# Router work of two token groups spread over two slots of each shared pass, with eight instead of nine shared tiles ahead of the routed experts

## The chip, the cores and the metric

The kernel runs on one core of a Trainium2 chip. The metric is device time in microseconds, as the median of several runs. Beside it stands one execution that was profiled; its trace has the spans, the waits and the granted clock of TensorE that are read below. Engines are called PE (TensorE, matmuls), ACT (ScalarE), DVE (VectorE), POOL (GpSimd) and SP (SyncE); PEld is PE's weight load.

## The reference, cut to what matters

One transformer layer over 2 x 1024 tokens of width 512: causal attention of 16 heads, then a mixture of 64 experts of which each token takes 6, at most 128 tokens an expert, plus a shared expert over all tokens.

```python
x = x + ga * attention(layernorm(x) * (1 + ca) + sa)
h = layernorm(x) * (1 + cb) + sb                       # the kernel's h2
scores = softmax(h @ gate_w.T)                         # 64 logits a token
topk_w, topk_idx = top_k(scores, 6)
pos = place of (token, expert) in that expert's list   # a running count over all tokens
# a token whose pos is 128 or more is dropped by that expert
y = sum over the 6 experts e of topk_w * (silu(h @ w_gate[e]) * (h @ w_up[e])) @ w_down[e]
y = y + (silu(h @ sh_gate.T) * (h @ sh_up.T)) @ sh_down.T
x = x + gb * y
```

An expert needs its list of tokens, so no routed expert can start before the router has placed all 2048 tokens. The shared expert needs only h.

## The kernel before, in words

Tokens go in 16 tiles of 128, four tiles to a group, so there are four groups 0 to 3. The attention comes first. The router's work for groups 0 and 1 lies beside the last attention round and behind it. That of groups 2 and 3 lies between the first **shared items**.

An item is one tile of the shared expert or one routed expert. The shared expert is split in two halves of 352 columns, so a shared item is two **passes**; a routed item is one. The order of items is a list: FIRST shared items, then the 64 routed experts with some shared items spread between them, then the shared items that are left. Every engine runs through the same passes n = 0, 1, 2, ... in its own program, and they meet at semaphores.

- PE, pass n (L1116): gate half `half(n, 0)`; transpose of the previous pass's hidden rows `turn_hidden(n - 1)`, which waits for DVE's `gu` of pass n-1; where the pass is an item's last, `turn_rows` of the next item; up half `half(n, 1)`; `down(n - 1)`, which waits for `gt_out`; then the router pieces that WITH_PASS names for this pass: `th` (transposes of h2), `lg` (logits), `pos` (running counts, waits for `pick_ready`).
- ACT, pass n (L1288): silu of the gate half, the rounded copy of the hidden rows, the copy of the next item's rows, then `after_pass(n)`: `deviation` (a square root), `exp_logits`, or `keep_h` (four copies out of PSUM). Silu, square root and exponential each need another function table.
- DVE, pass n (L1716): `rest_of_hidden(n - 1)`, which gives `gt_out`; `weigh(n - 2)`; `rest_of_rows` of the next item, which in the second pass of an item (odd n here) waits for that pass's up half; `gu` of pass n, which waits for silu and up half; then `after_pass(n)`.

The router's steps on DVE for a group of four tiles: `normalize` (one tile a call, gives h2), `pick` in five parts 0 to 4 (maximum and subtraction; softmax; the top 8 and their indices; one-hot rows; sums of them), `count` and `place` (slot numbers). `count` and `place` of a group are followed by `scatter` on POOL: 24 indirect transfers into a slot list in DRAM. After the fourth scatter SP loads the list, DVE turns it into indices in `take_slots` (L1718, in pass 2*FIRST-1), and POOL gathers the experts' rows from h2 with them (L529). POOL's order is set by SCATTER_AT and ROUTED_AT: at which item it issues which scatter, and at which item it waits for the indices.

`stage_after` (L1549) is what DVE does between attention and the first pass. It ends with `add(3, 3)`, and PE's first `turn_rows` (L1115) waits for that. `rest_of_shared(1)` (L1401) makes the low parts of the second half's shared weights, for which pass 1's gate half waits.

Of the kernel before, what the change touches and what calls it, by code (L numbers as in the profile page):

```python
# [33 lines left out]
KD = D // P  # L34
# [5 lines left out]
GT = 4  # L40
# [42 lines left out]
def build(nc, x, wqkv, bqkv, wo, bo, gatew, wgu, wd, shgu, shd, c, wmod, out):  # L83
# [11 lines left out]
    with ExitStack() as ctx:  # L95
# [265 lines left out]
        XB = 6  # L361
        AB = 4
        NI = E + NT
        FIRST, LAST = 9, 2
        BETWEEN = NT - FIRST - LAST
        order = [("shared", t) for t in range(FIRST)]
        for e in range(E):
# [6 lines left out]
        def item(m):  # L374
            return order[m]
# [71 lines left out]
        def four(kind, it):  # L447
            return [(kind, it, n) for n in range(4)]

        AFTER = [("pos", 0, 0), ("lg", 1, 0), *four("op", 2), *four("op", 3), ("pos", 1, 0)]  # L450
        AFTER_BANKS = (5, 4, 7, 0, 1, 2, 3, 5, 7, 0, 6)
        WITH_PASS = {2: [*four("th", 2), ("lg", 2, 0)], 5: [("pos", 2, 0)], 7: [*four("th", 3), ("lg", 3, 0)],
                     10: [("pos", 3, 0)]}
        WITH_BANKS = (5, 7, 4)
        SCATTER_AT = {0: 1, 2: 2, 4: 3}
        ROUTED_AT = 7
        bank_of, one_before, in_bank = {}, {}, {}
        in_order = [BESIDE[u] for u in sorted(BESIDE)] + AFTER + [key for n in sorted(WITH_PASS) for key in WITH_PASS[n]]
        for n, key in enumerate(in_order):
# [114 lines left out]
        def next_item(n):  # L574

            if n < 0:
                return 0
            return passes[n][0] + 1 if last_unit[passes[n][0]] == n and passes[n][0] + 1 < NI else None
# [9 lines left out]
        with nc.Block() as block:  # L588
# [548 lines left out]
            def _(act):  # L1137
# [40 lines left out]
                def keep_h(it, k):  # L1178
                    if it:
                        act.wait_ge(lg_mm, it)  # L1180
                    act.wait_ge(h2t_mm, it * KD + k + 1)
                    nc.scalar.copy(h2T[:, k, :], psum[:, bank_of["th", it, k], :]).then_inc(h2t_out, 1)

                def deviation(it):
                    act.wait_ge(l2_var, it + 1)
                    nc.scalar.activation(std3[it % 2], var3[it % 2], ACT.Sqrt).then_inc(l2_std, 1)

                def exp_logits(it):
                    act.wait_ge(r_sub, it + 1)
                    nc.scalar.activation(lexp[:, :, :], lsub[:, :, :], ACT.Exp).then_inc(r_exp, 1)  # L1190
# [20 lines left out]
                def after_pass(n):  # L1211

                    if n == 0:
                        deviation(3)
                    elif n in (2, 7):
                        for k in range(KD):
                            keep_h(2 if n == 2 else 3, k)
                    elif n in (3, 8):
                        exp_logits(2 if n == 3 else 3)

                def step(g, b, last):
                    it = g * B + b
# [87 lines left out]
            def _(dve):  # L1310
# [104 lines left out]
                def add(it, t):  # L1415
                    row, u = xs[it % 2][:, t, :], it % 2
                    dve.wait_ge(x3_in[u], (it // 2 + 1) * 16)
                    dve.wait_ge(y_mm, it * GT + t + 1)
                    nc.vector.tensor_tensor(row, row, psum[:, bank_of["op", it, t], :], ALU.add).then_inc(x1_done, 1)
                    wait_alone(dve, x1_done, it * GT + t + 1)  # L1420
                    moment(nc.vector.bn_stats(stats3[:, t, :], row))
                    if t < GT - 1:
                        return
                    wait_alone(dve, l2_v, l2[0])
                    for q in range(GT):
                        moment(nc.vector.bn_aggr(mv3[u][:, q, :], stats3[:, q, :]))
                    dve.wait_ge(l2_v, l2[0])
                    nc.vector.tensor_scalar(var3[u], mv3[u][:, :, 1], EPS, None, ALU.add).then_inc(l2_var, 1)
# [57 lines left out]
                def count(it):  # L1486

                    dve.wait_ge(pick_ready, it + 1)
                    if it >= 2:
                        dve.wait_ge(placed[it % 2], it // 2 * GT * TOPK * 16)  # L1490
                    then(nc.vector.tensor_reduce(gsum[:, :], picked[:, :, :].rearrange("p t e -> p e t"), AX_X,
                                                 ALU.add))
                    then(nc.vector.tensor_tensor(carry[:, :], carry[:, :], gsum[:, :], ALU.add))
                    dve.wait_ge(pos_mm, it + 1)
                    then(nc.vector.tensor_copy(carry_bf[:, :], carry[:, :]))
                    for t in range(GT):
                        i_ = nc.vector.tensor_tensor(
                            hot_pos[:, t], hot[:, t],
                            psum[:, bank_of["pos", it, 0], t * E:(t + 1) * E].rearrange("p (o e) -> p o e", o=1)
                            .broadcast_to([P, TOPK, E]), ALU.mult)  # L1500
                    i_.then_inc(pos_read, 1)
# [47 lines left out]
                def stage_after():  # L1549
                    count(0)  # L1550
                    place(0)
                    add(2, 0)
                    pick(1, [0])
                    add(2, 1)
                    pick(1, [1, 2])
                    add(2, 2)
                    pick(1, [3])
                    add(2, 3)
                    pick(1, [4])
                    rest_of_shared(0)  # L1560
                    add(3, 0)
                    add(3, 1)
                    add(3, 2)
                    count(1)
                    place(1)
                    add(3, 3)

                def after_pass(n):

                    if n == 0:  # L1570
                        rest_of_shared(1)
                        normalize(2, 0)
                    elif n == 1:
                        for t in range(1, GT):
                            normalize(2, t)
                    elif n == 2:
                        pick(2, [0])
                    elif n == 3:
                        pick(2, [1, 2])
                        normalize(3, 0)  # L1580
                    elif n == 4:
                        pick(2, [3, 4])
                    elif n == 5:
                        count(2)
                        place(2)
                    elif n == 6:
                        for t in range(1, GT):
                            normalize(3, t)
                    elif n == 7:
                        pick(3, [0])  # L1590
                    elif n == 8:
                        pick(3, [1, 2])
                    elif n == 9:
                        pick(3, [3, 4])
                    elif n == 10:
                        count(3)
                        place(3)

                def step(g, b, last):
# [55 lines left out]
                def rest_of_rows(m):  # L1655
                    if m is None or item(m)[0] == "routed":
                        return
                    dve.wait_ge(xt_out, m + 1)
                    if shared_before(m):
                        dve.wait_ge(u_mm, last_unit[shared_item[shared_before(m) - 1]] + 1)  # L1660
                    nc.vector.tensor_tensor(xeT_parts[1][:, :, :].rearrange("p k c -> p (k c)"), psum[:, 0, :],
                                            xeT_parts[0][:, :, :].rearrange("p k c -> p (k c)").bitcast(F32),
                                            ALU.subtract).then_inc(xt_lo, 1)
# [52 lines left out]
                for n, (m, q) in enumerate(passes):  # L1716
                    kind, e = item(m)
                    if n == 2 * FIRST - 1:  # L1718
                        take_slots()
                    rest_of_hidden(n - 1)  # L1720
                    weigh(n - 2)
                    rest_of_rows(next_item(n))
                    dve.wait_ge(silu_done, n + 1)
                    dve.wait_ge(u_mm, n + 1)
                    wait_for(dve, gt_mm, n - 1)
                    nc.vector.tensor_tensor(gu[n % 2], sil[n % 2], psum[:, 3, 0:F], ALU.mult).then_inc(gu_out, 1)
                    if kind == "routed":
                        dve.wait_ge(wd_hi, e + 1)
                        for rows, ks in FULL_AND_REST:
                            i_ = nc.vector.tensor_tensor(wd_parts[e % 2][1][0:rows, ks, :],  # L1730
                                                         wd_of(wbuf[e % WB])[0:rows, ks, :],
                                                         wd_parts[e % 2][0][0:rows, ks, :].bitcast(F32), ALU.subtract)
                        i_.then_inc(wd_lo, 1)
                    after_pass(n)
# [43 lines left out]
```

## Time and profile before

| | us |
|---|---|
| runs, median of 3 (lowest to highest) | 1443.17 (1441.28 to 1443.3) |
| the profiled execution, its own time | 1439.88 |
| its span, first to last instruction | 1438.0 |
| PE busy over the span | 1355.2 (94%) |
| DVE busy | 839.3 (58%) |
| ACT busy | 597.9 (42%) |

The span is the part of the time in which instructions run; 1.88 us of the profiled execution lie around it. The profiled execution is 3.3 us below the median of the runs. A share of busy time is a mean over stages: attention to about 650 us, the front shared passes from 689 to 849 us, and the routed experts behind them.

### The profile page before, as it was taken

The page shows a single profiled execution, that of the slowest core. Times are in us where ns is not written, and L with a number is a line of the kernel's source. Part 1 is how long each engine was busy: PE and PEld are TensorE (multiplying, and loading weights), DVE is VectorE, ACT ScalarE, POOL GpSimd, SP SyncE. Part 2 cuts the span into 40 slices and gives each one's busy share as a digit, 9 for nine tenths or more (in the row PEclk, how much of TensorE's full clock was granted, in tenths as well). Part 3 has the DMA queues.
Part 4 walks back from the last instruction along what each step waited for, and adds up shares of the span by engine and source line. Part 5 has one row for each costly group of instructions (what it writes and reads, how often), then busy time and mean ns, then how long its engine had stood idle before and what let it go on. Part 6 is the DMA issues. An engine that isn't in the chain of part 4 may idle for free.

```text
span 1438.0 us, 25274 instructions
## 1 busy us (share of the span) xinstructions
PE 1355.2 (94%) x8816; PEld 952.6 (66%) x8816; DVE 839.3 (58%) x1672; ACT 597.9 (42%) x1304; POOL 388.6 (27%) x364
## 2 busy tenths in 40 slices
PE   6999989998999998889698899999999999999997
PEld 3456555665666665464588887777777777777786
DVE  3556556565656565688555426656655655664662
ACT  2356656564656573542222123334433334333331
POOL 0120202010111170006826543233332233333331
PEclk9999999999999999999799999999999999999999
DMA  8672505150514295416221459989989999999952
GB/s 328 154 215 75 115 22 115 42 119 18 118 56 100 69 180 183 160 60 226 71 48 31 143 124 340 342 252 353 355 265 331 345 286 324 343 306 299 338 121 33
DMA packets 85927, 266.26 MB, mean 185 GB/s; under 512 B 14688, under 2 KB 15072, under 8 KB 76256
## 3 DMA queue, kind: packets, MB, share of 16 engines
q1 hardware_dynamic: 38352, 172.98, 36.4%
q0 software_dynamic: 24016, 47.55, 15.7%
q10 hardware_dynamic: 23424, 43.98, 9.1%
q8 instruction: 78, 1.28, 0.4%
q14 instruction: 57, 0.47, 0.1%
HBM read 191.97 MB, written 41.58 MB: 162 GB/s over the span
## 4 chain that ended last, share of the span: by engine, by line
PE 85%; DVE 7%; issue 4%; ACT 2%; DMA 1%; POOL 0%; DVEq 0%; SPq 0%; ACTq 0%; POOLq 0%
PE psum L1068 21%; PE psum L1108 14%; PE psum L884 12%; PE psum L1073 8%; PE psum L911 8%; PE psum L899 6%; PE psum L924 5%; PE psum L1057 2%; PE psum L974 2%; PE psum L1087 2%; DVE arena2b L1380 1%; PE psum L988 1%; PE psum L901 1%; PE psum L831 1%; PE psum L932 1%
## 5 line engine op out<-in xcount | busy, mean ns | idle before, releaser
L1068 PE MATMUL psum<-wbuf,arena 128*128 128x352 f32 x1024 | 324.0, 459 | 0.0
L1380 DVE TENSOR_REDUCE arena2b<-psum 128x1 f32<-128x128 f32 (+7 forms) x256 | 192.0, 753 | 146.0 <-PE psum L901 143.4
L1068 PEld LDWEIGHTS psum<-wbuf,arena 128*128 128x128 f32 x1024 | 189.1, 190 | 87.3
L1169 ACT ACTIVATE arena2b<-psum,arena2b 128x128 f32<-128x128 f32 (+7 forms) x256 | 189.8, 742 | 128.6 <-DVE arena2b L1380 123.8
L1292 ACT ACTIVATE arena<-psum 128x352 f32<-128x352 f32 x96 | 44.5, 463 | 416.0 <-PE psum L1068 256.4
L1672 DVE TENSOR_TENSOR guT_lo<-psum,guT_hi 128x256 fp32r<-128x256 f32 x192 | 59.3, 350 | 260.5 <-ACT guT_hi L1284 260.1
L816 POOL DMA_INDIRECT out<-arena,slot_tok x64 | 104.8, 1637 | 328.5 <-DMA out<-arena,slot_tok 247.1
L884 PE MATMUL psum<-hT,wg 128*128 128x512 f32 x384 | 184.5, 609 | 1.9 <-ACT arena2a L304 1.9
L911 PE MATMUL psum<-ident,arena2b 128*128 128x128 f32 x1152 | 176.0, 279 | 7.0 <-DVE arena2b L330 4.7
L899 PE MATMUL psum<-ks,qs 128*128 128x512 f32 (+3 forms) x384 | 150.9, 452 | 13.6 <-issue 7.8
L330 ACT COPY arena2b<-psum 128x512 f32<-128x512 f32 (+2 forms) x192 | 101.7, 530 | 101.5 <-PE psum L911 100.7
L911 PEld LDWEIGHTS psum<-ident,arena2b 128*128 128x128 f32 x1152 | 125.0, 142 | 14.7 <-DVE arena2b L330 7.4
L338 POOL CAST arena2a<-arena2a 128x512 fp32r<-128x512 f32 x28 | 17.1, 610 | 403.4 <-ACT arena2a L304 335.2
L1304 ACT CAST wd_hi<-wbuf 128x1024 fp32r<-128x1024 f32 (+1 forms) x128 | 100.4, 832 | 49.4 <-issue 49.4
L1730 DVE TENSOR_TENSOR wd_lo<-wbuf,wd_hi 128x1024 fp32r<-128x1024 f32 (+1 forms) x128 | 116.5, 952 | 3.9 <-ACT wd_hi L1304 2.8
L776 POOL DMA_INDIRECT slot_dram<-entry,dest_u x96 | 102.5, 1067 | 54.4 <-issue 28.0
L884 PEld LDWEIGHTS psum<-hT,wg 128*128 128x128 f32 x384 | 68.2, 196 | 56.8 <-issue 53.1
L899 PEld LDWEIGHTS psum<-ks,qs 128*128 128x128 f32 x384 | 64.3, 191 | 60.4 <-issue 48.9
L330 DVE COPY arena2b<-psum 128x128 f32<-128x128 f32 (+3 forms) x192 | 92.4, 481 | 11.0 <-PE psum L911 10.8
L1073 PE MATMUL psum<-sh_hi,xeT_hi 128*128 128x352 f32 x256 | 89.0, 348 | 6.9 <-issue 5.5
L1108 PE MATMUL psum<-wd_hi,guT_hi 128*128 128x512 f32 (+1 forms) x192 | 91.8, 478 | 0.0
L1694 DVE SCALAR_TENSOR_TENSOR arena<-psum,arena,rowsB 128x512 f32<-128x512 f32 x128 | 89.3, 737 | 0.0
(161 smaller groups left out, 2156.2 us busy)
## 6 DMA issues: line engine op xcount, KB each, us to landing
wbuf<-wgu SPq DMA_DIRECT2D x64, 1408.0 KB, 8.8
wbuf<-wd ACTq DMA_DIRECT2D x61, 512.0 KB, 5.6
qs<-arena2a SPq DMA_DIRECT2D x124, 128.0 KB, 2.4
ks<-arena2a SPq DMA_DIRECT2D x124, 128.0 KB, 2.4
wbuf<-wd ACTq DMA_DIRECT2D x61, 192.0 KB, 9.1
wm<-wmod SPq DMA_DIRECT2D x6, 1024.0 KB, 13.9
xs<-x SPq DMA_DIRECT2D x4, 1024.0 KB, 12.6
out<-boga POOLq DMA_DIRECT2D x32, 128.0 KB, 11.2
```

What stands on the lines that cost most here:

```text
L330: ins = nc.scalar.copy(dst, src) if mine == 0 else nc.vector.tensor_copy(dst, src)
L776: pool.indirect_dma_start(out=slot_dram, out_offset=bass.IndirectOffsetOnAxis(ap=dest_u[it % 2][:, t, k:k + 1], axis=0), in_=entry[it % 2] ...
L816: pool.indirect_dma_start(out=out, out_offset=bass.IndirectOffsetOnAxis(ap=slot_tok[:, t:t + 1], axis=0), in_=dsc[m % AB], in_offset=None, ...
L884: last = nc.tensor.matmul(psum[:, p_bank(r, p), :], wg[:, k * 3 + part, :], hT[:, k, b * S + n * GN:b * S + (n + 1) * GN], start=(k == 0), ...
L899: nc.tensor.matmul(s[:, a:e], qs[b][:, h, i * P:(i + 1) * P], ks[b][:, h, a:e], start=True, stop=(e < w))
L911: last = nc.tensor.transpose(psum[:, BANKS[m % 2], (j - j0) * P:(j - j0 + 1) * P], prob[:, n % 4, j * P:(j + 1) * P], ident[:, :])
L1068: last = nc.tensor.matmul(psum[:, 2 + up, 0:F], xeT[m % 2][:, k, :], gu_of(wbuf[e % WB])[:, k, cols], start=(k == 0), stop=(k == KD - 1))
L1073: last = nc.tensor.matmul(psum[:, 2 + up, 0:F], xeT_parts[x][:, k, :], gu_of(sh_parts[q][w])[:, k, cols], start=(k == 0 and (x, w) == PROD ...
L1108: last = nc.tensor.matmul(psum[:, d_bank(m), :], guT_parts[n % 2][x][0:w, k, :], parts[y][0:w, k, :], start=(q == 0 and k == 0 and (x, y) ...
L1169: nc.scalar.activation(prob[:, n % 4, 0:w], s_bank(n)[:, 0:w], ACT.Exp, bias=low[:, i % 2, h:h + 1], scale=-1.0, accum_out=den[:, i % 2, h ...
L1380: nc.vector.tensor_reduce(low[:, i % 2, h:h + 1], s_bank(n)[:, 0:(i + 1) * P], AX_X, ALU.min)\
L1730: i_ = nc.vector.tensor_tensor(wd_parts[e % 2][1][0:rows, ks, :], wd_of(wbuf[e % WB])[0:rows, ks, :], wd_parts[e % 2][0][0:rows, ks, :].bi ...
```

## The change

FIRST goes from 9 to 8, so 16 instead of 18 shared passes stand ahead of the routed experts, and six instead of five shared items between them. The router work of groups 2 and 3 moves forward: on PE from passes 2, 5, 7 and 10 to passes 0, 2, 4 and 6; on DVE into `after_pass` and a new function `in_pass(n)`, which stands ahead of pass n's `gu`; on ACT the second square root goes from pass 0 to pass 1, where the exponential of group 2 follows it. In `stage_after`, `count(1)` and `place(1)` go between the additions of group 3, and PE's `pos` of group 1 goes ahead of two of that group's projections. POOL takes the scatters at items 0, 1 and 3 and the indices at item 5.

```diff
@@ -361,7 +361,7 @@
         XB = 6
         AB = 4
         NI = E + NT
-        FIRST, LAST = 9, 2
+        FIRST, LAST = 8, 2
         BETWEEN = NT - FIRST - LAST
         order = [("shared", t) for t in range(FIRST)]
         for e in range(E):
@@ -447,13 +447,14 @@
         def four(kind, it):
             return [(kind, it, n) for n in range(4)]
 
-        AFTER = [("pos", 0, 0), ("lg", 1, 0), *four("op", 2), *four("op", 3), ("pos", 1, 0)]
-        AFTER_BANKS = (5, 4, 7, 0, 1, 2, 3, 5, 7, 0, 6)
-        WITH_PASS = {2: [*four("th", 2), ("lg", 2, 0)], 5: [("pos", 2, 0)], 7: [*four("th", 3), ("lg", 3, 0)],
-                     10: [("pos", 3, 0)]}
+        AFTER = [("pos", 0, 0), ("lg", 1, 0), *four("op", 2), ("op", 3, 0), ("op", 3, 1), ("pos", 1, 0), ("op", 3, 2),
+                 ("op", 3, 3)]
+        AFTER_BANKS = (5, 4, 7, 0, 1, 2, 3, 5, 6, 7, 0)
+        WITH_PASS = {0: [*four("th", 2), ("lg", 2, 0)], 2: [("pos", 2, 0)], 4: [*four("th", 3), ("lg", 3, 0)],
+                     6: [("pos", 3, 0)]}
         WITH_BANKS = (5, 7, 4)
-        SCATTER_AT = {0: 1, 2: 2, 4: 3}
-        ROUTED_AT = 7
+        SCATTER_AT = {0: 1, 1: 2, 3: 3}
+        ROUTED_AT = 5
         bank_of, one_before, in_bank = {}, {}, {}
         in_order = [BESIDE[u] for u in sorted(BESIDE)] + AFTER + [key for n in sorted(WITH_PASS) for key in WITH_PASS[n]]
         for n, key in enumerate(in_order):
@@ -1211,12 +1212,16 @@
                 def after_pass(n):
 
                     if n == 0:
+                        for k in range(KD):
+                            keep_h(2, k)
+                    elif n == 1:
                         deviation(3)
-                    elif n in (2, 7):
+                        exp_logits(2)
+                    elif n == 4:
                         for k in range(KD):
-                            keep_h(2 if n == 2 else 3, k)
-                    elif n in (3, 8):
-                        exp_logits(2 if n == 3 else 3)
+                            keep_h(3, k)
+                    elif n == 5:
+                        exp_logits(3)
 
                 def step(g, b, last):
                     it = g * B + b
@@ -1559,41 +1564,44 @@
                     pick(1, [4])
                     rest_of_shared(0)
                     add(3, 0)
+                    count(1)
                     add(3, 1)
+                    place(1)
                     add(3, 2)
-                    count(1)
-                    place(1)
                     add(3, 3)
 
                 def after_pass(n):
 
                     if n == 0:
                         rest_of_shared(1)
-                        normalize(2, 0)
                     elif n == 1:
-                        for t in range(1, GT):
+                        pick(2, [1, 2])
+                    elif n == 2:
+                        count(2)
+                    elif n == 3:
+                        for t in range(0, 4):
+                            normalize(3, t)
+                    elif n == 5:
+                        pick(3, [1, 2])
+                    elif n == 6:
+                        count(3)
+
+                def in_pass(n):
+
+                    if n == 0:
+                        for t in range(0, 4):
                             normalize(2, t)
+                    elif n == 1:
+                        pick(2, [0])
                     elif n == 2:
-                        pick(2, [0])
+                        pick(2, [3, 4])
                     elif n == 3:
-                        pick(2, [1, 2])
-                        normalize(3, 0)
-                    elif n == 4:
-                        pick(2, [3, 4])
+                        place(2)
                     elif n == 5:
-                        count(2)
-                        place(2)
+                        pick(3, [0])
                     elif n == 6:
-                        for t in range(1, GT):
-                            normalize(3, t)
+                        pick(3, [3, 4])
                     elif n == 7:
-                        pick(3, [0])
-                    elif n == 8:
-                        pick(3, [1, 2])
-                    elif n == 9:
-                        pick(3, [3, 4])
-                    elif n == 10:
-                        count(3)
                         place(3)
 
                 def step(g, b, last):
@@ -1720,6 +1728,7 @@
                     rest_of_hidden(n - 1)
                     weigh(n - 2)
                     rest_of_rows(next_item(n))
+                    in_pass(n)
                     dve.wait_ge(silu_done, n + 1)
                     dve.wait_ge(u_mm, n + 1)
                     wait_for(dve, gt_mm, n - 1)
```

## Rows read from the trace of the kernel before

**Rows 1.** The page's first line.
```profile
span 1438.0 us, 25274 instructions
```

**Rows 2.** Busy time by stretch: window, its length, PE, PEld, DVE, ACT, POOL, PEclk, DMA share, GB/s.
```profile
850.00:950.00 100.00, 100.00 (x428) 72.37 (x427) 60.23 (x100) 38.12 (x78) 26.47 (x22) 1.00 0.98 319
```

**Rows 3.** PE in order of time: start, us, instruction, idle before it and releaser.
```profile
689.27 1.12 PE L1057 MATMUL psum<-ident,xe 128*128 128x128 f32 x4 [9.60 <-DVE xs L1419]
```

**Rows 4.** Waits, 690 to 850 us: who for whom, us in total, times, longest.
```profile
PE psum L1108 <- DVE guT_lo L1672: 6.3, 4, 2.8
...
PE psum L1073 <- issue: 5.5, 1, 5.5
...
PE psum L1108 <- DVEq L1689: 2.9, 1, 2.9
```

**Rows 5.** Chain of work, 690 to 850 us: start, us, engine, tile, line, count.
```profile
704.15 3.86 PE psum L1073 x12
...
722.63 4.67 PE psum L988 x32
...
727.30 3.63 PE psum L1073 x12
...
734.92 1.28 ACT L1190
...
736.21 0.43 ACT lexp L1190
...
747.36 1.92 PE psum L1073 x12
...
750.58 0.51 DVE arena L1726
...
758.86 3.79 PE psum L1108 x9
...
772.25 3.76 PE psum L988 x32
...
804.74 4.18 PE psum L1108 x9
...
808.92 2.74 PE psum L1073 x12
...
820.57 2.09 PE psum L1108 x9
...
826.82 2.08 PE psum L1108 x9
...
834.62 2.77 POOL out L814 x3
```

**Rows 6.** DVE in order of time: start, us, instruction, idle before it and releaser.
```profile
736.66 0.42 DVE L1458 TENSOR_REDUCE arena<-lexp 128x4 f32<-128x256 f32 x1 [0.61 <-ACT lexp L1190]
...
739.98 0.18 DVE L1434 RECIPROCAL arena<-arena 128x4 f32<-128x4 f32 x1
...
741.65 0.61 DVE L1672 TENSOR_TENSOR guT_lo<-psum,guT_hi 128x256 fp32r<-128x256 f32 x2
...
742.61 1.96 DVE L1473 TENSOR_TENSOR hot<-iota_e,arena 128x384 f32<-128x384 f32 x4
...
747.69 0.61 DVE L1672 TENSOR_TENSOR guT_lo<-psum,guT_hi 128x256 fp32r<-128x256 f32 x2
...
751.01 0.60 DVE L1491 TENSOR_REDUCE arena<-picked 128x64 f32<-128x256 bf16 x1
...
754.32 1.93 DVE L1506 TENSOR_REDUCE arena<-hot_pos 128x6 f32<-128x384 f32 x4
...
758.19 0.62 DVE L1672 TENSOR_TENSOR guT_lo<-psum,guT_hi 128x256 fp32r<-128x256 f32 x2 [0.23 <-DVE entry L1515]
...
840.28 0.19 DVE L1704 CAST slot_tok<-slots 128x64 uint32<-128x64 f32 x1
```

**Rows 7.** POOL in order of time.
```profile
803.99 1.06 POOL L776 DMA_INDIRECT slot_dram<-entry,dest_u  x1 [11.50 <-DVEq L105]
```

## The prediction

> **What bounds the kernel now.** I read the routed stretch first. In a 100 us window of it PE is busy for all 100 us at a granted clock of 1.00 [rows 2]. There PE alone sets the time: a shared item that moves from the front into this stretch costs there the same matmuls at the same full clock, so one item less in front and one more behind cancel. What the change can win or lose lies between the end of attention and the first routed expert. In that stretch I read PE in order of time, then its waits, then the chain of work. PE first idles 9.60 us for DVE's last addition and starts the shared passes at 689.27 [rows 3]. Behind that the waits are 5.5 us ahead of pass 1, for the second half's low weights, 6.3 us in four pieces for `gt_out`, the longest 2.8, and 2.9 us behind `place(3)` [rows 4]: 14.7 us, in which PE waits for DVE. The reader is to see that DVE does router work there in blocks longer than the slack, and PE stops behind each. The clock is the second loss. A gate half takes 1.92 us at 2.4 GHz, but 3.86 behind the wait of 5.5; a down product takes 2.09, but 3.79 and 4.18 behind waits of 2.8 and 2.9, and the half after the latter 2.74 [rows 5]. The logits of group 3 took 3.76 us, those of group 2 4.67, and the half after those 3.63 [rows 5].
>
> **What the change removes.** The start stays: up to `add(3, 3)` DVE has the same list of operations in another order, so the 9.60 us and the 689.27 stay [rows 3]. In pass 0 four `normalize` now stand ahead of `gu`. One with its reciprocal lasts from 739.98 to 741.65, 1.67 us, the reciprocal about 0.21 of it [rows 6]; four take 0.21 + 4 x 1.46 = 6.05. They lie under pass 0's matmuls, which run for about 9 us from 689.27 to the pass's end at 698.7 (704.15 less the wait of 5.5) [rows 3 to 5]. So h2 is ready when PE comes to the transposes and logits of group 2, and these fill the wait of 5.5: DVE is making the low weights meanwhile. Should `normalize` come late, its excess would be PE's wait. All 14.7 us of waits named above thus leave their old places, the two short waits of the logits for their copies and the wait for the first gather stay.
>
> **What the change adds.** I take each wait as what DVE does between two events, less what PE has to do. An even pass of PE lasts 826.82 - 820.57 = 6.25 us [rows 5]. DVE may begin its `in_pass` in an odd pass only 1.30 us after the up half: it ends at 749.28, `gu` starts at 750.58 after the copy of the next rows [rows 5]. `gu` takes 0.43 (750.58 to the 751.01 of the next operation), `rest_of_hidden` 0.54 (741.65 to 742.61, less 0.43) [rows 5, 6].
>
> A, pass 2, `down(1)`: ACT copies the rows, 0.63; loads the square root's table, 1.28, and takes the root, about 0.2 (an estimate; the activation of 256 columns takes 0.43); loads the exponential's table, 1.28, and runs it, 0.43 [rows 5]. That is 3.8 after the up half. Parts 1 and 2 of `pick` run from 736.66 to 739.98, 3.32 [rows 6], `rest_of_hidden` 0.54, semaphores about 0.1: 7.75. PE has 6.25 to do. Wait 1.5.
> B, pass 2, `pos`: parts 3 and 4 run from 742.61 to 747.69, 5.08 [rows 6], and start with `gt_out`, as `down(1)` does, 2.09. Wait 3.0.
> C, pass 4, `turn_hidden(3)`: 1.30 + `place` 3.87 (754.32 to 758.19 [rows 6]) + `gu` 0.43 = 5.6 after the up half; PE has a down product and a half, 4.0. Wait 1.6.
> D, pass 4, `down(3)`: four `normalize` 6.05 + 0.54; PE has 6.25 - 4.0 = 2.25. Wait 4.35.
> E, pass 6, `down(5)`: as A, without the square root. Part 0 of `pick` is two operations like that of 0.42 at 736.66 [rows 6], 0.95 together with their semaphores, so its end is 2.25 after the up half; the table loads meanwhile; + 0.43 + 3.32 + 0.54 + 0.1 = 6.65. Wait 0.4, or 1.6 if the load starts only behind part 0.
> F and G are B and C once more for group 3: 3.0 and 1.6.
> `count`, 3.31 (751.01 to 754.32 [rows 6]), stands in passes 2 and 6 behind `gu`, while PE runs `pos`, a half, a transpose and another pass's worth; it costs nothing.
> The sum is 15.45 us of new waits against 14.7 removed: +0.75.
>
> What is queued behind: at B the matmuls of pass 3 stand behind `pos` in PE's order, and DVE cannot go on to `place(2)` before pass 3's up half. At D everything of group 3 stands behind `down(3)`.
>
> A rule of the Trainium skill bears on A. In the rows the exponential starts at 736.21, 0.01 us behind the end of its table load [rows 5]. The Trainium skill (ScalarE: Activation LUTs, What ACT_TABLE_LOAD costs) adds to a load of about 1283 ns a drain of about 1380 ns; the trace does not agree. By that figure, as an estimate, A would be 2.8 us longer and the sum +3.5 instead of +0.75.
>
> **The clock.** Losses of before by row: 3.86 - 1.92 = 1.95; 4.67 - 3.76 = 0.9 and 3.63 - 1.92 = 1.7 at the logits; 3.79 - 2.09 = 1.7; 4.18 - 2.09 = 2.1 and 2.74 - 1.92 = 0.8: 9.15 us [rows 5]. No row shows the new waits, so I price each by these. Logits of group 2: PE comes to them from a pass at half clock, which is nearest to the row of 4.67: 2.6, bounds 0 and 2.6. A and B lie close together: 2.9 as behind the wait of 2.9, bounds 1.7 and 2.9. F alone: 2.3, the same bounds. D is longer than any wait that kept the clock, and the logits of group 3 follow at once: 1.7 for the down product and 2.6 for the logits and the half behind them, 4.3; low 1.7; high 2.9 + 3.8 (logits wholly at half speed, twice 3.76) + 1.7 = 8.4. C and G: 0, the high end 1.7 each. Sum 12.1, bounds 5.1 and 20.2. Against 9.15 that is +2.95, bounds -4.05 and +11.05.
>
> **The rest costs nothing.** POOL: `scatter(3)` issued its 24 transfers from 803.99 to 834.62 [rows 5, 7], and the slots were used at 840.28 [rows 6], 36.3 us after the first. In the change `place(3)` stands in pass 7 and `take_slots` behind pass 14's `gu`: seven passes of at least 6.25, 43.8 us. The cover is a little under 7.5 us, as POOL has yet to see `place(3)`; beyond it each us is one of PE's. `scatter(2)` follows `place(2)` by the same 31 us and is through before `place(3)`, four passes with D and F later. SP's stores of h2 only come earlier, and the expert weights wait for `place(3)` as now.
>
> In all 0.75 + 2.95 = +3.7 us. The profiled execution would go from a span of 1438.0 [rows 1] and a time of 1439.88 to 1441.7 and 1443.6. The median of the runs, 1443.17, is 3.3 above the profiled time; on it the sum gives 1446.9. I forecast 1447.
>
> **The rivals.** 0.2% or 2.9 us is about what a measurement of this kernel tells from no change: under 1440.3 is faster, over 1446.1 slower.
>
> 1. Faster: the clock stays up. PE has work in the old gap of 5.5, the logits of group 2 run like those of group 3, and only the shorter loss stands behind B, F and D: clock term -4.05, sum -3.3, 1439.9. It decides when the clock costs under 5.5 us. For it: the same logits cost 3.76 in one group [rows 5]. Against it: waits of 2.8 and 2.9 both lowered the clock to half speed [rows 4, 5], and B, D and F are longer. The Trainium skill (TensorE: Matmul & The Clock Gate, What's actually happening) calls the window over which activity is judged "free-running"; by it the same code may fall on either side, which agrees with the two logits rows.
> 2. No change: waits and slow clock overlap. Where PE is at half speed ahead of `pos`, `down(1)` takes 3.8 instead of 2.09, and B and F shrink by 1.7 each, as DVE's work does not slow with PE: sum +0.3, 1443.5. For it: A stands right ahead of B. Against it: the half speed comes after a wait, not within it, and 2.09 us are soon over.
> 3. Slower by more: ACT holds the exponential longer than its rows, one more 1.28 for each load of the table. A grows by 2.6 and E by 1.0: 1450.5. Against it the 0.01 us above.
> 4. Slower by more: the slots come late. POOL issues 24 transfers; were each 0.5 us slower, 12 us less the 7.5 of cover would be PE's: 1451.4.
>
> **How the numbers follow.** The forecast's mechanism, DVE's blocks stop PE at new places for about as long and the clock falls there at least as much, has a chance of 0.56, with a range of its own from 1445 to 1452; 0.05 of it lies within 0.2%. Rival 1 has 0.17, rival 2 0.20, rival 3 0.03, rival 4 0.04. Faster 0.17; same 0.20 + 0.05 = 0.25; slower 0.51 + 0.07 = 0.58. The range goes from rival 1's edge, 1440.5, to 1453, which is 6 above the sum: D and the logits at their high ends (+4.1) and one of C and G at its own (+1.7). Left out are rival 1 beyond its edge and the worst of everything at once, less than 2 in 10.
>
> **What would show it.** Pass 1's gate half follows the logits of group 2 without the 5.5 us. `pos` waits for DVE's sums about 3 us, twice; `down(3)` about 4 us behind `normalize`; `turn_hidden` of passes 3 and 7 about 1.6 for `gu`. Between 720 and 790 us the granted clock falls three times or more. The stretch from the first routed half to the end grows by one shared item, some 13 us (two passes of 6.25 and a turn of rows), at clock 1.00; the stretch ahead of it shrinks by 3.7 less than that. The prediction is wrong if `pos` finds `pick_ready` set, if DVE ends `normalize` of group 3 before PE needs it, or if the clock stays at 1.00 through passes 2 to 7.

## The result and the profile after

The changed kernel takes 1437.27 us, median of 15 runs (1435.23 to 1440.64). The kernel before, run beside it, takes 1443.3 (15 runs, 1440.0 to 1448.95). The ratio is 0.9959, interval 0.9947 to 0.9970: 6.0 us faster. I had forecast 1447.0, so the sign was wrong, and the result lies below the range.

The first line of the changed kernel's page answers to [rows 1]. Its profiled execution took 1435.99 us.

```profile
span 1434.1 us, 25273 instructions
```

PE of the changed kernel in order of time (columns as in [rows 3]); only instructions that PE stood idle for.

```profile
689.01 1.11 PE L1058 MATMUL psum<-ident,xe 128*128 128x128 f32 x4 [8.93 <-DVE xs L1424]
...
697.62 2.02 PE L981 MATMUL psum<-ident,h 128*128 128x128 f32 x16 [0.47 <-DVE h L1448]
700.50 3.76 PE L989 MATMUL psum<-gw,h2T 128*128 128x64 f32 x32 [0.85 <-ACT h2T L1183]
...
716.85 0.50 PE L1109 MATMUL psum<-sh_hi,guT_hi 128*128 128x512 f32 x1 [1.70 <-DVE guT_lo L1680]
721.85 0.19 PE L996 MATMUL psum<-picked,before_bf 128*128 128x64 bf16 x1 [2.64 <-DVE picked L1487]
...
734.43 0.55 PE L1088 MATMUL psum<-ident,arena 128*128 128x128 f32 x3 [1.77 <-DVE arena L1735]
740.97 0.79 PE L1109 MATMUL psum<-sh_hi,guT_hi 128*128 128x512 f32 x1 [4.09 <-DVE guT_lo L1680]
...
763.48 0.50 PE L1109 MATMUL psum<-sh_hi,guT_hi 128*128 128x512 f32 x1 [0.55 <-DVE guT_lo L1680]
768.47 0.19 PE L996 MATMUL psum<-picked,before_bf 128*128 128x64 bf16 x1 [2.64 <-DVE picked L1487]
...
781.27 0.55 PE L1088 MATMUL psum<-ident,arena 128*128 128x128 f32 x3 [1.94 <-DVE arena L1735]
...
828.22 0.66 PE L1058 MATMUL psum<-ident,xe 128*128 128x128 f32 x4 [1.17 <-DMA xe<-h_dram,slot_tok]
```

The idle time in brackets is the reading. The 5.5 us ahead of pass 1 are gone: the logits of group 2 stand there, at 700.50. From 716.85 on come the seven waits that the prediction called A to G, each at the instruction and for the producer it named.

The chain of work of the changed kernel (columns as in [rows 5]) shows what PE's work cost behind them.

```profile
704.26 1.98 PE psum L1074 x12
...
722.61 3.37 PE psum L1074 x12
...
740.97 4.21 PE psum L1109 x9
...
748.28 3.75 PE psum L989 x32
...
769.04 2.90 PE psum L1074 x12
```

Pass 1's half now takes 1.98 us, where it took 3.86 [rows 5]. Both groups' logits take 3.76 and 3.75. Behind B the half takes 3.37, behind F 2.90, and behind D the down product 4.21. The same as stretches, first the kernel before, then the changed one (columns as in [rows 2]; the eighth number is the granted clock as a share of 2.4 GHz, so 0.50 is 1.2 GHz):

```profile
697.00:704.00 7.00, 1.68 (x8) 1.40 (x6) 5.21 (x5) 1.97 (x3) 6.03 (x4) 0.74 0.05 14
704.00:716.00 12.00, 11.85 (x62) 11.40 (x63) 6.64 (x13) 2.47 (x7) 9.26 (x10) 0.83 0.02 1
...
736.00:752.00 16.00, 14.16 (x94) 12.74 (x93) 13.34 (x38) 4.26 (x10) 0.86 (x1) 1.00 0.21 36
...
780.00:828.00 48.00, 43.95 (x250) 40.04 (x249) 24.19 (x66) 8.97 (x24) 28.77 (x30) 0.93 0.38 108
```

```profile
697.00:704.00 7.00, 5.67 (x49) 5.25 (x48) 5.70 (x5) 2.06 (x4) 5.78 (x5) 1.00 0.45 161
704.00:716.00 12.00, 11.15 (x70) 10.44 (x69) 5.11 (x22) 6.83 (x12) 9.26 (x10) 1.00 0.03 2
...
736.00:752.00 16.00, 11.05 (x64) 9.50 (x63) 5.24 (x10) 2.05 (x4) 12.35 (x13) 0.79 0.20 66
...
780.00:828.00 48.00, 45.79 (x267) 42.62 (x267) 13.18 (x34) 8.50 (x26) 28.11 (x29) 1.00 0.38 109
```

Between 697 and 704 us PE was busy for 1.68 us before and is busy for 5.67 now, and the clock at 704 to 716 rises from 0.83 to 1.00. D takes some of it back at 736 to 752.

**Where the time went.** The measure I use from here on is the **front**: from PE's first `turn_rows` to its first transpose of gathered rows. Before it is 844.92 - 689.27 = 155.65 us. After it is 828.22 - 689.01 = 139.21, with one item less. An item is 12.94 by the starts of the down products (two passes, 6.25 + 6.69), so the change is -3.5. The start is 0.26 earlier, the rest of the span 12.80 longer, an item but for 0.14. That is the -3.9 of the spans. By the medians it is -6.0: the profiled execution of before is 3.4 under its median, that of the changed kernel 1.3 under. What makes up those 2.1 us I can't tell from the traces.

Each run also has a mean granted clock, in which half clock counts as 0.5. In 24 and 29 runs of the kernel before its median is 0.975 and 0.976, in the 15 and 11 of the change 0.979 both times; the two traces have 0.975 and 0.980. So neither trace is an unusual one in this. The gap of 0.003 to 0.004 is worth 4 to 6 us of 1440, an estimate and an upper one, as half clock costs nothing while PE waits. Most of the gain can therefore be clock.

### The profile page after: what moved, and what is told of

Same layout as the page of the kernel before. It is cut to its first block, busy times and chain, and to the rows that moved or that the text cites. A ratio compares the mean times of both kernels' runs of the same rounds, so it can differ in the third digit from the quotient of the medians.

```text
span 1434.1 us, 25273 instructions
## 1 busy us (share of the span) xinstructions
PE 1350.4 (94%) x8816; PEld 947.7 (66%) x8816; DVE 837.5 (58%) x1672; ACT 597.1 (42%) x1303; POOL 394.2 (27%) x364
## 4 chain that ended last, share of the span: by engine, by line
PE 83%; DVE 8%; issue 4%; ACT 2%; DMA 1%; POOL 1%; DVEq 0%; SPq 0%; ACTq 0%; POOLq 0%
PE psum L1069 21%; PE psum L1109 13%; PE psum L885 12%; PE psum L912 8%; PE psum L1074 6%; PE psum L900 6%; PE psum L925 5%; PE psum L1058 2%; PE psum L975 2%; PE psum L1088 2%; DVE arena2b L1385 1%; PE psum L902 1%; PE psum L989 1%; PE psum L832 1%; PE psum L933 1%
## 5 line engine op out<-in xcount | busy, mean ns | idle before, releaser
L912 PEld LDWEIGHTS psum<-ident,arena2b 128*128 128x128 f32 x1152 | 125.1, 143 | 14.7 <-DVE arena2b L330 7.4
```

Of the source, the lines that this page charges most:

```text
L912: last = nc.tensor.transpose(psum[:, BANKS[m % 2], (j - j0) * P:(j - j0 + 1) * P], prob[:, n % 4, j * P:(j + 1) * P], ident[:, :])
```

## The experiments

| kernel | median us (runs) | ratio to before, interval | span | front | items in front |
|---|---|---|---|---|---|
| before | 1443.3 (15) | | 1438.0 | 155.65 | 9 |
| the change | 1437.27 (15) | 0.9959 (0.9947 to 0.9970) | 1434.1 | 139.21 | 8 |
| the change again | 1437.72 (11) | 0.9949 (0.9928 to 0.9970) | 1434.9 | 139.12 | 8 |
| group 2 early | 1434.24 (6) | 0.9937 (0.9913 to 0.9961) | 1431.0 | 144.50 | 9 |
| nine in front | 1438.89 (12) | 0.9981 (0.9963 to 1.0000) | 1435.5 | 151.72 | 9 |
| change, waits filled | 1443.15 (12) | 0.9999 (0.9985 to 1.0013) | 1440.3 | 145.08 | 8 |
| before, waits filled | 1442.05 (12) | 0.9998 (0.9982 to 1.0014) | 1439.9 | 154.95 | 9 |
| change, short fills | 1433.08 (6) | 0.9931 (0.9904 to 0.9958) | 1430.9 | 133.78 | 8 |
| before, short fills | 1437.70 (12) | 0.9971 (0.9946 to 0.9996) | 1435.5 | 149.52 | 9 |
| spread further | 1422.87 (4) | 0.9850 (0.9815 to 0.9886) | 1423.2 | 135.50 | 9 |

The kernel before stood at 1442.0 (29 runs) beside group 2 early, nine in front and the two with waits filled, and at 1443.57 (24 runs) beside the change again, the two with short fills and spread further. The ratios are over all runs and need not be those of the medians. A fill is a product that only keeps PE busy.

**Group 2 early: the kernel before with one part of the change.** Only `normalize`, transposes and logits of group 2 move into pass 0, and the second square root to pass 1.

```diff
-        WITH_PASS = {2: [*four("th", 2), ("lg", 2, 0)], 5: [("pos", 2, 0)], ...
+        WITH_PASS = {0: [*four("th", 2), ("lg", 2, 0)], 5: [("pos", 2, 0)], ...
@@ ACT, after_pass
-                    if n == 0:
+                    if n == 1:
                         deviation(3)
-                    elif n in (2, 7):
+                    elif n in (0, 7):
...
@@ DVE, after_pass
-                        normalize(2, 0)
-                    elif n == 1:
-                        for t in range(1, GT):
-                            normalize(2, t)
@@ DVE, ahead of pass 0's gu
+                    if n == 0:
+                        for t in range(GT):
+                            normalize(2, t)
```

> The kernel before, with one part of the change alone: group 2's normalize in pass 0 ahead of gu, its transposes and logits at the end of pass 0, the second square root in pass 1. Nine shared items in front, everything else at its old place. Theory (waits as summed, clock over-priced; the gain is the filled 5.5 us wait and the clock that stays up behind it): the 5.5 us wait of pass 1 and the 0.5 us wait of pass 2 go, the slow halves and logits behind them (1.95 + 2.6 us) too, so 9 to 11 us faster than before, about 1433, and thus faster than the whole change. Rival (the gain of the change is in the two slots per pass and the item moved back, the pass-0 work only shifts): less than 3 us faster than before.

It takes 1434.24 us, 7.8 under before by medians. In its trace the front is 11.2 shorter and the span 7.0, as PE starts 2.7 later and the routed part is 1.5 longer. PE of this kernel in order of time, then two stretches of it:

```profile
704.03 3.76 PE L988 MATMUL psum<-gw,h2T 128*128 128x64 f32 x32 [0.86 <-ACT h2T L1182]
...
733.52 0.50 PE L1108 MATMUL psum<-sh_hi,guT_hi 128*128 128x512 f32 x1 [1.90 <-DVE guT_lo L1668]
...
751.63 0.66 PE L1108 MATMUL psum<-sh_hi,guT_hi 128*128 128x512 f32 x1 [2.86 <-DVE guT_lo L1668]
...
787.00 0.50 PE L1108 MATMUL psum<-sh_hi,guT_hi 128*128 128x512 f32 x1 [1.19 <-DVE guT_lo L1668]
...
797.40 0.47 PE L1108 MATMUL psum<-sh_hi,guT_hi 128*128 128x512 f32 x1 [2.95 <-DVEq L1685]
...
836.44 0.66 PE L1057 MATMUL psum<-ident,xe 128*128 128x128 f32 x4 [2.34 <-DMA xe<-h_dram,slot_tok]
```

```profile
704.00:716.00 12.00, 11.96 (x83) 11.59 (x84) 4.45 (x7) 4.24 (x7) 9.56 (x9) 1.00 0.04 7
...
797.00:802.00 5.00, 4.60 (x26) 4.22 (x27) 1.31 (x3) 0.31 (x1) 3.78 (x5) 1.00 0.88 326
```

The wait of 5.5 is gone, and no wait takes its place. The logits take 3.76, and the stretch behind them is at 1.00. This is the step that I had priced wrongly, seen alone. By the rows the gain at the place itself is the wait, 5.47, and pass 1's half at full clock, 1.95: 7.4, near the 7.8 of the medians. That they are near is in part luck, since the 11.2 of the one front hold more: here the clock did not fall in the logits (2.6 in before) nor behind the wait of 2.95 at 797.40 (2.9 in before), but it fell 1.2 us behind the end of the wait of 1.90, and again behind the front, at the first gather. So the falls at other places move when work moves.

**Nine in front: the change with FIRST at 9.**

```diff
-        FIRST, LAST = 8, 2
+        FIRST, LAST = 9, 2
```

> The changed kernel with nine instead of eight shared items ahead of the routed experts. Theory (a shared item costs PE the same in front and between experts): within 1.5 us of the changed kernel, about 1437; the wait for the first gather stays about 1 us. Rival (the item is cheaper between the experts, where transfers could be the limit): slower than the changed kernel by 3 us or more.

Its front is 12.5 to 12.6 longer than the change's, one item, and its span 0.6 and 1.4 longer than the two of the change. The medians differ by 1.6 us, 0.1%, and the intervals of the two ratios overlap: what the item's place costs is no more than can be told here. It has the waits of the changed kernel within 0.1 us (0.53, 1.69, 2.64, 1.78, 4.09, 0.55, 2.64, 1.95).

This run tells one thing more. It has nine items in front, like group 2 early, and differs from that kernel by the rest of the change: the two slots a pass, and the order of work in `stage_after` and on POOL. It is slower: 1438.89 against 1434.24, the front 151.72 against 144.50. Its waits ahead of the gathered rows sum to 15.9 us, those of group 2 early (1.90, 2.86, 1.19, 2.95) to 8.9; the wait for the rows gives 1.4 of it back. So the change is a part that gains and a rest that loses, and the first is larger. The waits point to the slots as what loses; the order in `stage_after` and on POOL was not run alone.

**Both kernels with their waits filled.** PE runs products of the identity into a free part of PSUM ahead of each wait, so that it stays busy while it waits. If the clock behind the waits costs something, the kernel with fills is faster.

```diff
+                def fill(bank, count):
+                    for _ in range(count):
+                        nc.tensor.matmul(psum[:, bank, 384:512], ident[:, :], ident[:, :], start=True, stop=True)
@@ the change: ahead of pos, turn_hidden (passes 4, 8) and down (passes 2, 4)
+                        fill(bank, {2: 20, 3: 20}.get(it, 0))
...
+                        pe.wait_ge(gt_out, n - 1)
+                        fill(1, {4: 12, 8: 13}[n])
...
+                        pe.wait_ge(silu_done, n + 1)
+                        fill(2, {2: 11, 4: 33}[n])
@@ before: ahead of pass 1's gate half and down (passes 4, 6, 11)
+                        pe.wait_ge(silu_done, n)
+                        fill(2, {1: 44}[n])
...
+                        pe.wait_ge(silu_done, n + 1)
+                        fill(2, {4: 12, 6: 20, 11: 20}[n])
```

> The changed kernel with idle matmuls of 128 columns put in front of its waits (pass 2 and 6 counts, the two down products, the two hidden transposes), sized a little under each wait; the result is unchanged and the waits stay as long for DVE. Theory (the rest of what the change loses is clock behind these waits, about 5 us by the rows of the profile after): clock at 1.00 from pass 2 on, 3 to 5 us faster than the changed kernel, about 1433. Rival (clock costs are hidden under DVE's chain, as DVE decides when PE goes on): no faster than the changed kernel.

> The kernel before with such idle matmuls in front of its waits of 5.5, 1.8, 2.8 and 2.9 us. Theory (clock lost behind these waits is 1.95 + 1.7 + 2.9 us by the rows of the profile before): 5 to 7 us faster than before, about 1437. Rival (the clock behind a wait is hidden): no faster than before.

Neither decides the question, and both missed what I had expected. I had sized the fills at half of what they take, so they ran past the waits: 4.6 us in a wait of 2.64, 7.5 in one of 4.09, and in the kernel before 10.0 in the wait of 5.5. The front of the change grew by 5.9. What the clock gave and what the overlong fills took can't be told apart.

**The change again, and both fills at half length.**

```diff
@@ the change
+                        fill(bank, {2: 10, 3: 10}.get(it, 0))
+                        fill(1, {4: 6, 8: 7}[n])
+                        fill(2, {2: 6, 4: 16}[n])
@@ before
+                        fill(2, {1: 22}[n])
+                        fill(2, {4: 7, 6: 11, 11: 11}[n])
```

> The changed kernel once more, unedited, beside the runs that it is compared with, and a second trace of it. Theory (the clock loses less in it than the prediction summed, in every execution and not by the luck of one trace): again 4 to 8 us faster than before, and the logits of group 2 and the transposes ahead of them at granted clock 1.00. Rival (luck of one trace): the logits of group 2 run at half clock this time, and the time is within 3 us of before.

> As the run that filled the waits of the changed kernel, but with half as many idle matmuls, as each took 0.22 us instead of 0.11: now 1.3 to 3.6 us in waits of 1.7 to 4.1, so no wait gets longer. Theory (half clock behind the waits is the only thing left there, 13.9 us of low clock in the profile after): 3 to 5 us faster than the changed kernel, about 1433. Rival (DVE decides when PE goes on, so a slow PE behind a wait is hidden): within 2 us of the changed kernel.

> As the run that filled the waits of the kernel before, with half as many idle matmuls, now 4.9 us in the wait of 5.5, 1.6 in that of 1.8 and 2.5 in those of 2.8 and 2.9. Theory: the clock stays at 1.00 behind these waits; 5 to 8 us faster than before, about 1436. Rival (hidden): within 2 us of before.

The second trace of the change has the same waits and the same 3.76 at the logits, and so has nine in front, so those were not luck of one execution. From its chain:

```profile
701.22 3.76 PE psum L989 x32
```

In the change with short fills PE reads so, in order of time and then in the chain (L952 is the fill; each of its ten products stands as two records, 0.24 us together):

```profile
721.27 2.39 PE L952 MATMUL psum<-ident 128*128 128x128 f32 x20
724.05 0.20 PE L1001 MATMUL psum<-picked,before_bf 128*128 128x64 bf16 x1 [0.39 <-DVE picked L1498]
...
825.01 0.66 PE L1063 MATMUL psum<-ident,xe 128*128 128x128 f32 x4 [1.16 <-DMA xe<-h_dram,slot_tok]
```

```profile
724.63 2.01 PE psum L1079 x12
...
741.65 2.35 PE psum L1114 x9
...
767.61 2.01 PE psum L1079 x12
```

DVE's blocks are as long as in the change; PE only works in the meantime. What is won is clock: 3.37 to 2.01 behind B, 4.21 to 2.35 behind D, 2.90 to 2.01 behind F. The front is 5.3 to 5.4 shorter than the change's two. That is the price of the slow clock behind A to G, measured.

In the kernel before, the short fills shorten the front by 6.1. Some 1.3 of it is pass 0, ahead of every fill, where the clock rose earlier (5.7 us after the pass's start, 8.7 in before). In its PE order, though, the logits of group 3 take longer, and three stretches around them show where the clock fell:

```profile
765.39 4.89 PE L992 MATMUL psum<-gw,h2T 128*128 128x64 f32 x32 [0.86 <-ACT h2T L1192]
```

```profile
753.50:765.25 11.75, 10.87 (x65) 9.68 (x65) 7.12 (x13) 3.48 (x8) 9.15 (x9) 1.00 0.26 90
765.25:767.75 2.50, 2.36 (x21) 2.39 (x22) 0.00 (x0) 0.04 (x1) 1.89 (x3) 1.00 0.05 7
767.75:774.00 6.25, 6.25 (x27) 6.18 (x27) 0.85 (x2) 0.06 (x1) 4.72 (x6) 0.50 0.02 1
```

PE comes to them at 2.4 GHz, waits 0.86 us for ACT's copy as everywhere, and in the middle of the logits, with PE busy, the clock falls. The row of 4.67 [rows 5] is of the same kind. In the kernel before, again:

```profile
708.50:722.50 14.00, 12.76 (x77) 11.28 (x75) 6.94 (x13) 4.04 (x11) 10.65 (x11) 1.00 0.23 76
722.50:725.25 2.75, 2.62 (x24) 2.65 (x24) 0.00 (x0) 0.03 (x1) 2.13 (x3) 1.00 0.05 7
725.25:731.00 5.75, 5.75 (x25) 5.68 (x24) 0.85 (x2) 0.03 (x1) 2.37 (x3) 0.50 0.21 46
```

The ten profiled kernels hold 20 such groups of logits. Three took 4.67 to 4.89 us (group 2 in before, group 3 in the change filled and in before with short fills); the other 17 took 3.75 or 3.76. All 20 stand behind the same wait of 0.85 to 0.88 us; in the three the clock fell 2.4 to 2.6 us behind its end. Whether the logits of before lose their clock in every execution is not shown, as there is one trace of it; its other runs lose about as much clock as that one (0.975), at whatever place.

**Spread further.** If the waits are DVE's blocks less what PE has meanwhile, shorter blocks should take them away. Group 2 stays in pass 0. The rest goes in smaller pieces: part 4 of `pick` a pass behind part 3, `pos` in passes 3 and 7, the tiles of `normalize(3)` one, one and two, `count` and `place` in passes 4 and 8 on either side of `gu`. FIRST is 9, and the square root goes back to pass 0.

```diff
-        FIRST, LAST = 8, 2
+        FIRST, LAST = 9, 2
-        WITH_PASS = {0: [*four("th", 2), ("lg", 2, 0)], 2: [("pos", 2, 0)], 4: [*four("th", 3), ("lg", 3, 0)],
-                     6: [("pos", 3, 0)]}
+        WITH_PASS = {0: [*four("th", 2), ("lg", 2, 0)], 3: [("pos", 2, 0)], 4: [*four("th", 3), ("lg", 3, 0)],
+                     7: [("pos", 3, 0)]}
@@ DVE, after_pass
+                    elif n == 2:
+                        pick(2, [4])
+                        normalize(3, 0)
+                    elif n == 3:
+                        normalize(3, 2)
+                        normalize(3, 3)
+                    elif n == 4:
+                        place(2)
...
@@ DVE, in_pass
+                        pick(2, [3])
+                    elif n == 3:
+                        normalize(3, 1)
+                    elif n == 4:
+                        count(2)
...
```

> A version that keeps the group 2 work in pass 0 but sizes every slot to the slack that the waits show: second square root back in pass 0; parts 3 and 4 of the pick in two slots (in pass and after pass 2, 6); counts one pass later on PE (passes 3 and 7); group 3's normalize over passes 2 and 3; count in pass 4 and 8, place behind it; nine shared items in front. Theory (each wait is DVE's block less PE's own work, as in the prediction): waits of 0.5, 1.1, 0.5 and 0.9 instead of 15.3 us in the changed kernel, and little half clock: 12 to 18 us faster than the changed kernel's 15.3 us of waits allow, about 1422 to 1427. Rival (the waits are made by something else than the length of the blocks): no faster than the run with group 2 early alone, about 1434.

It takes 1422.87 us, 1.5% under before. Its PE in order of time, two stretches, and its waits from 845 us on (who for whom, us in total, times, longest):

```profile
715.35 0.50 PE L1109 MATMUL psum<-sh_hi,guT_hi 128*128 128x512 f32 x1 [0.74 <-DVE guT_lo L1687]
723.87 0.47 PE L1109 MATMUL psum<-sh_hi,guT_hi 128*128 128x512 f32 x1 [1.57 <-DVEq L1704]
...
750.84 0.50 PE L1109 MATMUL psum<-sh_hi,guT_hi 128*128 128x512 f32 x1 [0.55 <-DVE guT_lo L1687]
...
773.40 0.47 PE L1109 MATMUL psum<-sh_hi,guT_hi 128*128 128x512 f32 x1 [2.02 <-DVEq L1704]
```

```profile
697.00:820.00 123.00, 116.33 (x730) 107.57 (x731) 67.14 (x166) 30.23 (x71) 78.93 (x77) 1.00 0.27 71
1100.00:1300.00 200.00, 194.76 (x864) 144.63 (x863) 113.49 (x193) 70.67 (x150) 64.42 (x49) 1.00 0.96 304
```

```profile
PE psum L1058 <- DMA xe<-h_dram,slot_tok: 4.5, 3, 1.8
```

The waits for DVE's router blocks are 4.9 us in four places (I had expected 0.5, 1.1, 0.5 and 0.9), and the clock stays at 1.00 from 697 to 820. The front is 20.2 us shorter than before. The span is only 14.8 shorter: PE stands idle for 5.2 us between 1100 and 1300, with DMA at 0.96, and waits 4.5 for gathered rows; in the kernel before PE was busy for all 200 us there. Of a gain in the front, a part can be given back in the routed stretch. Why the rows come later there was not tested.

## Why the prediction was wrong

- **The gap of 5.5** was filled as said. `normalize` came 0.47 us late, which is PE's wait, as the prediction allowed for.
- **The new waits** were right. A to G measure 1.70, 2.64, 1.77, 4.09, 0.55, 2.64, 1.94: 15.33 for a forecast of 15.45. A's ACT part too: the exponential stands 0.01 us behind its table's load.

```profile
711.12 1.28 ACT L1191 ACT_TABLE_LOAD   x1
712.41 0.42 ACT L1191 ACTIVATE lexp<-lsub 128x256 f32<-128x256 f32 x1
```

The Trainium skill (ScalarE: Activation LUTs, What ACT_TABLE_LOAD costs) would add a drain of about 1380 ns there; the trace of the changed kernel does not agree, as that of before did not.
- **The clock is the step that failed.** It was to cost 12.1 us behind the new places against 9.15 behind the old. By the rows it costs 5.65: nothing at the logits of either group (forecast 2.6, and 2.6 of D's 4.3), 1.45 behind A and B (2.9), 2.1 and 0.4 at D's down product and transposes (1.7), 1.0 and 0.7 behind F (2.3), nothing behind C and G. The short fills, another way to it, give 5.3 to 5.4. The largest error were the two groups of logits, which I priced by the row of 4.67 because PE comes to group 2's from a pass at half clock. The row is not of that kind: its logits began at 2.4 GHz and the clock fell within them. In group 2 early, where half clock lasts until 700.6 us, 3.4 before the logits begin, they take 3.76 all the same. B and F did lower the clock, but for less than the rows I took for them; D cost about its 1.7 and the slow transposes. Why the clock falls in 3 groups of logits and not in 17 stays open. To take it for chance, at 2.6 x 3/20 = 0.4 a group on both sides, would not have been enough: the forecast would still be +1.1, and the gain is there in the medians of two sets of runs (6.0 and 5.9).
- **The sum.** Waits +0.6 (15.33 - 14.7), `normalize` late +0.5, the first gather +0.3 (1.17 for 0.83), clock behind the waits 5.65 - 9.15 = -3.5, and pass 0 itself -1.3 (8.14 us from its start to its end, 9.41 before). That is -3.4 for a measured -3.5, where +3.7 stood. It comes out so well by luck, as the two clock terms are not counted alike: the 9.15 leaves out transposes behind the half of 3.63 that were 0.6 slower, and 2.09 is too little for a down product behind a wait, which takes 2.35 at full clock (short fills, above). Counted alike they are about 5.4 and 9.3, and the sum is -3.8. Pass 0's -1.3 is clock too, and the prediction had nothing for it. The granted clock rose 8.7 us after the pass's start in before and 5.7 in the change. It does not hang on what stands in pass 0, as group 2 early, with the change's pass 0, has 8.7. It may hang on the order ahead of it: all six traces with the change's `stage_after` have 5.7 to 6.0 and a wait of 8.9 ahead of the pass; of the four with before's, where the wait is 9.6, three have 8.7 and one, before with short fills, 5.7. That order was not run alone.
- **The rivals.** Rival 1 had the direction, and the logits as it said. Its condition, a clock that costs under 5.5 us, is met only just, by the 5.3 to 5.4 of the short fills and not by the 5.65 of the rows. It said 1439.9; pass 0 and the difference between the medians and the profiles lie beyond its edge. Rival 2 is false: the waits B and F did shrink, by 0.4 each, not by 1.7. (The argument against it, that half speed comes after a wait and not within it, was misread: in before the clock was at half from 701.4 us on, 2.8 before the wait of 5.5 ended.) Rivals 3 and 4 are false: no longer load, and `take_slots` made PE wait for no more than the 1.17 at the gather.
- **What would show it.** Right: the gate half behind the logits, waits A to G, half clock three times from 720 to 790 us, the routed stretch longer by an item. Wrong: the stretch ahead of it shrank by 16.4, which is the item and 3.5, not the item less 3.7.

## What to carry to other kernels

Before a row at half clock is used as a price, read the granted clock ahead of it. A fall amid work (3 of 20 groups here) is no price for the same work elsewhere, and a fall behind a wait is a price with a wide range. Price a move of work in parts, since here one part gained 7.8 us and the rest gave 4.7 back by the medians. A wait behind another engine's block is its length less the work in between, so where such waits remain, shorten the block rather than only move it (with nine items in front, 1438.89 us with long blocks and 1422.87 with short ones).

## What the runs showed of the hardware

- Waits of one length end at either clock. Behind 2.86 us the kernel before ran its down product in 4.18 us [rows 5]; behind 2.95, at the same work, group 2 early stays at 1.00 (the stretch 797 to 802 above). The Trainium skill (TensorE: Matmul & The Clock Gate, What's actually happening) calls the window over which activity is judged "free-running", which agrees with these two rows.
- The clock can fall while PE has work, in the midst of the logits (4.89 us for 3.76), 2.4 to 2.6 us behind the last wait, which was 0.86.
- One kernel loses a different amount of clock from run to run: of 24 runs of before, the fastest (1434.42 us) has the highest mean clock, 0.984, and the slowest (1452.91) the lowest, 0.969.
- A product of 128 columns in f32 stands as two records and takes 0.24 us, twice what I had sized the fills by.
